# Alignment distances with the context rows on the partitions, and one transfer per lane and direction

**Trace summary.** One profiled execution on the slowest core, in us unless ns is written; L12 is line 12 of the kernel. 1 busy time (PEld: TensorE's weight loads), 2 busy tenths in 40 slices (PEclk: granted clock), 3 DMA queues, 4 the chain that ended last, 5 costly groups with the idle time before them and its releaser, 6 DMA issues.

```text
span 343.5 us, 5533 instructions; the slowest of 8 cores (339.4 to 343.5 us)
## 1 busy us (share of the span) xinstructions
PE 234.2 (68%) x1805; PEld 188.8 (55%) x1805; DVE 217.2 (63%) x1125; ACT 98.2 (29%) x288; POOL 26.7 (8%) x67
## 2 busy tenths in 40 slices
PE   5999999999999998889960000000260569899972
PEld 4856668899899776685840000000250239799751
DVE  0376753545343676464476999999999887553554
ACT  0467840522211778433333000000000001231660
POOL 2000001000003520101102000000000000002500
PEclk9999999999999999999995555555585557999997
DMA  7998999400005900000000000000100000000000
GB/s 171 293 325 271 294 319 310 103 0 2 0 2 158 309 26 0 3 2 0 3 2 10 17 7 1 1 0 2 27 16 0 0 1 2 0 2 1 1 2 8
DMA packets 11999, 23.09 MB, mean 67 GB/s; under 512 B 3385, under 2 KB 5569, under 8 KB 11586
## 3 DMA queue, kind: packets, MB, share of 16 engines
q1 hardware_dynamic: 11970, 22.73, 22.3%
HBM read 22.04 MB, written 0.07 MB: 64 GB/s over the span
## 4 chain that ended last, share of the span: by engine, by line
PE 49%; DVE 33%; issue 8%; ACT 4%; DMA 2%; POOL 2%; SPq 0%; POOLq 0%; DVEq 0%; ACTq 0%
PE bank L293 7%; PE bank L688 7%; DVE arena L1203 7%; DVE best L1199 6%; PE bank L353 6%; DVE best L1193 5%; PE bank L674 4%; PE bank L369 4%; DVE arena L1374 3%; PE bank L565 3%; PE bank L1466 2%; PE bank L391 2%; ACT probs L446 2%; PE bank L1477 2%; DMA arena<-w_wk 2%
## 5 line engine op out<-in xcount | busy, mean ns | idle before, releaser
L293 PE MATMUL bank<-ident 128*128 128x128 f32 x332 | 47.8, 303 | 72.0 <-DVE arena L1203 69.9
L293 PEld LDWEIGHTS bank<-ident 128*128 128x128 f32 x332 | 44.9, 215 | 73.4 <-issue 70.3
L353 PE MATMUL bank<-work 128*128 128x256 f32 (+1 forms) x160 | 31.8, 391 | 0.0
L1193 DVE TENSOR_TENSOR best<-arena 64x16 f32<-64x16 f32 x158 | 26.7, 169 | 7.9 <-DMA arena<-arena 2.1
L688 PE MATMUL bank<-xnT,arena 128*128 128x256 f32 x128 | 29.2, 381 | 0.6 <-DVE work L755 0.6
L1203 DVE TENSOR_TENSOR_SCAN arena<-best,arena 64x17 f32<-64x17 f32 x158 | 29.2, 185 | 0.1
L446 ACT ACTIVATE probs<-logit,nmx 128x256 f32<-128x256 f32 x48 | 24.0, 501 | 16.6 <-DVE nmx L487 16.6
L286 POOL TENSOR_TENSOR rstd<-ve,neghalf 128x2 f32<-128x2 f32 (+1 forms) x8 | 5.2, 646 | 273.0 <-DVE ve L277 273.0
L353 PEld LDWEIGHTS bank<-work 128*128 128x128 f32 (+1 forms) x160 | 23.0, 188 | 5.8 <-issue 2.9
L688 PEld LDWEIGHTS bank<-xnT,arena 128*128 128x128 f32 x128 | 23.7, 190 | 4.0 <-DVE work L755 1.0
L369 PE MATMUL bank<-ident,probs 128*128 128x128 f32 x160 | 22.6, 278 | 3.4 <-ACT probsT L456 1.7
(11 more groups left out here) (290 smaller groups left out, 398.3 us busy)
## 6 DMA issues: line engine op xcount, KB each, us to landing
arena<-w_g SPq DMA_DIRECT2D x1, 2176.0 KB, 13.9
arena<-w_u SPq DMA_DIRECT2D x1, 2176.0 KB, 19.0
arena<-w_d SPq DMA_DIRECT2D x1, 2176.0 KB, 23.7
arena<-w_w SPq DMA_DIRECT2D x1, 2048.0 KB, 18.3
arena<-w_gate SPq DMA_DIRECT2D x1, 1792.0 KB, 14.0
arena<-w_up SPq DMA_DIRECT2D x1, 1792.0 KB, 18.6
arena<-w_wk SPq DMA_DIRECT2D x1, 512.0 KB, 5.9
arena<-w_wq SPq DMA_DIRECT2D x1, 512.0 KB, 8.5
```

The costliest lines, as they stand in the source:

```text
L293: pe.matmul(bk[:, 0:P], ident[:, :], ident[:, :], start=True, stop=True)
L353: last = pe.matmul(scores_at[u % 4][:, n * S:(n + 1) * S], qh, kh, start=True, stop=True)
L1193: dve.tensor_tensor(best[:, s % 2, 1:BW], cost3[:, s, 1:BW], cost3[:, s, 0:W], ALU.min).then_inc(sm_["best_ready"], 1)
```

**Timings so far.**

| | before |
|---|---|
| time, median of 3 runs (range) | 345.59 us (345.31 to 345.61) |
| profiled execution, span of the slowest core | 343.5 us |
| busy share: PE, DVE, ACT, POOL | 68%, 63%, 29%, 8% |
| normalised x written (DVE L280) | 170.68 to 171.28 us |
| first distance product to last correction | 172.75 to 182.56 us |
| first of the 158 steps | 184.60 us |
| start to start of two steps | 0.42 us |
| 158 steps end | about 251 us |

**Reference program.**

```python
def _pairwise_euclidean(a, b):            # a: context 256 x 128, b: layernorm(x) 256 x 128
    aa = jnp.sum(a * a, axis=-1)[:, None]
    bb = jnp.sum(b * b, axis=-1)[None, :]
    return jnp.sqrt(jnp.maximum(aa + bb - 2.0 * (a @ b.T), 0.0))
...
r = d_ij + jnp.minimum(jnp.minimum(up, left), diag)    # the cost recurrence over D, 256 x 256
```

**Change tried.** The distances are made with the 128 context rows of a direction on the 128 partitions, and the 256 columns in the free dimension, in the natural order. The product takes the context, scaled by -2 ahead of time, as weights; the norms of x are added to it in the same accumulation, by a product of ones with the squares of the transposed x; the norms of the context are a scalar per partition. x is transposed twice, each tile into two banks, one copy for VectorE and one for ScalarE. The square root is taken per direction, on 128x256. A transfer per lane and direction then writes 128 runs of 16 numbers from 128 partitions into one partition of `dskew`; direction 0 goes from SyncE's queue, direction 1 from ScalarE's. The small tables `to_lane` and `column`, the padded copies of x and two memsets at the start are gone.

```diff
         def small_act(act):
             ...
             act.activation(sqc[:, :], CX[:, :], ACT.Square).then_inc(sm_["sqc_ready"], 1)
+            for d in range(NDIR):
+                act.mul(m2c[:, d * HR:(d + 1) * HR], CX[:, d * S:d * S + HR], -2.0).then_inc(sm_["m2c_ready"], 1)
 
         def small_pe(pe):
 
             pe.wait_ge(sm_["sqc_ready"], 1)
-            for r, half, d in quarters:
-                o = d * S + half * DQ
-                last = pe.matmul(bY[r:r + LANES, 0:DQ], ones[:, 0:LANES], sqc[:, o:o + DQ], start=True, stop=True)
+            for d in range(NDIR):
+                last = pe.matmul(bY[:, d:d + 1], sqc[:, d * S:d * S + HR], ones[:, 0:1], start=True, stop=True)
             last.then_inc(sm_["aa_full"], 1)
...
         def dist_pe(pe):
-            ln_pe(pe, 4, bT[1], 13, 2)
-
-            pe.wait_ge(sm_["norms_ready"], T)
-            for t in range(T):
-                for r, half, d in quarters:
-                    i = t * NDIR + d
-                    last = pe.matmul(bT[0][r:r + LANES, 0:W], pk_["to_lane"][:, i * LANES:(i + 1) * LANES],
-                                     norms[:, i * W:(i + 1) * W], start=t == 0, stop=t == T - 1)
-            last.then_inc(sm_["bb_full"], 1)
-            pe.wait_ge(sm_["xf_ready"], NDIR)
-            for c in range(W):
-                for r, half, d in quarters:
-                    o = d * 2 * S + c
-                    i = d * S + half * DQ
-                    last = pe.matmul(bS[c // 8][r:r + LANES, (c % 8) * DQ:(c % 8 + 1) * DQ],
-                                     XN2[:, o:o + (LANES - 1) * W + 1:W], CX[:, i:i + DQ], start=True, stop=True)
-                if c % 8 == 7:
-                    last.then_inc(sm_["d_full"], 1)
+            nt = LN_TILES[4]
+            keep_warm(pe, bT[1], 13)
+            for t in range(nt):
+                pe.wait_ge(sm_["xn_ready"], sum(LN_TILES[:4]) + t + 1)
+                v = xn[:, t * D:(t + 1) * D]
+                pe.transpose((bLN, bY)[t][:, 0:P], v, ident[:, :]).then_inc(sm_["xnT_full"], 1)
+                pe.transpose(bO[t][:, 0:P], v, ident[:, :]).then_inc(sm_["xnT_again"], 1)
+            keep_warm(pe, bT[1], 2)
+            pe.wait_ge(sm_["m2c_ready"], NDIR)
+            for t in range(nt):
+                lo, hi = t * P, (t + 1) * P
+                pe.wait_ge(sm_["xf_ready"], t + 1)
+                for d in range(NDIR):
+                    pe.matmul(bS[d][:, lo:hi], m2c[:, d * HR:(d + 1) * HR], xnT[:, lo:hi], start=True, stop=False)
+                pe.wait_ge(sm_["sqx_ready"], t + 1)
+                for d in range(NDIR):
+                    last = pe.matmul(bS[d][:, lo:hi], ones[:, 0:P], sqx[:, lo:hi], start=False, stop=True)
+                    if t == nt - 1:
+                        last.then_inc(sm_["d_full"], 1)
...
         def dist_dve(dve, link):
             ln_dve(dve, link, 4)
             for t in range(T):
-
-                dve.wait_ge(sm_["sqx_ready"], t + 1)
-                dve.tensor_scalar(norms[:, t * NDIR * W:(t + 1) * NDIR * W], pk_["column"], sums[:, t:t + 1], None,
-                                  ALU.mult).then_inc(sm_["norms_ready"], 1)
-            dve.wait_ge(sm_["xnT_full"], 5)
-            dve.tensor_copy(XN2[:, 0:S], bLN[:, 0:S]).then_inc(sm_["xf_ready"], 1)
-            dve.tensor_copy(XN2[:, 2 * S:3 * S], bLN[:, 0:S][:, ::-1]).then_inc(sm_["xf_ready"], 1)
-            dve.wait_ge(sm_["bb_full"], 1)
-            link(dve.tensor_tensor(v3(wsum, DQ), aaq[:, :].unsqueeze(1).to_broadcast([P, W, DQ]),
-                                   bT[0][:, 0:W].unsqueeze(2).to_broadcast([P, W, DQ]), ALU.add))
-            for k in range(NDC):
-                a = d2[:, k * DCW:(k + 1) * DCW]
-                dve.wait_ge(sm_["d_full"], k + 1)
-                link(dve.scalar_tensor_tensor(out=a, in0=bS[k][:, :], scalar=-2.0,
-                                              in1=wsum[:, k * DCW:(k + 1) * DCW], op0=ALU.mult, op1=ALU.add))
-                dve.tensor_scalar(a, a, 0.0, None, ALU.max).then_inc(sm_["d_pos"], 1)
-
-            for k in range(NDC):
-                a, y, t = (v[:, k * DCW:(k + 1) * DCW] for v in (d2, dinv, dtmp))
-                dve.wait_ge(sm_["d_inv"], k + 1)
+                dve.wait_ge(sm_["xnT_full"], XNT4 + t)
+                dve.tensor_copy(xnT[:, t * P:(t + 1) * P], (bLN, bY)[t][:, 0:P]).then_inc(sm_["xf_ready"], 1)
+            for d in range(NDIR):
+
+                dve.wait_ge(sm_["d_full"], d + 1)
+                src = bS[d][:, 0:S]
+                dve.tensor_scalar(d2[:, d * S:(d + 1) * S], src[:, ::-1] if d else src, aa[:, d:d + 1], 0.0,
+                                  ALU.add, ALU.max).then_inc(sm_["d_pos"], 1)
+
+            for d in range(NDIR):
+                a, y, t = (v[:, d * S:(d + 1) * S] for v in (d2, dinv, dtmp))
+                dve.wait_ge(sm_["d_inv"], d + 1)
                 link(dve.tensor_tensor(t, a, y, ALU.mult))
                 link(dve.scalar_tensor_tensor(out=a, in0=t, scalar=-0.5, in1=y, op0=ALU.mult, op1=ALU.mult))
-                n = W // NDC
-                dve.scalar_tensor_tensor(out=dnat.rearrange("p (i c) -> p c i", c=BW)[:, 1 + k * n:1 + (k + 1) * n, :],
-                                         in0=a.rearrange("p (c i) -> p c i", i=DQ), scalar=1.5,
-                                         in1=t.rearrange("p (c i) -> p c i", i=DQ), op0=ALU.add,
+                dve.scalar_tensor_tensor(out=dnat[:, d * S:(d + 1) * S], in0=a, scalar=1.5, in1=t, op0=ALU.add,
                                          op1=ALU.mult).then_inc(sm_["d_done"], 1)
...
-        def skew(eng):
+        def skew(eng, d):
 
             eng.wait_ge(sm_["dpad_set"], 1)
-            eng.wait_ge(sm_["d_done"], NDC + 1)
+            eng.wait_ge(sm_["d_done"], d + 1)
             for n, (lo, hi) in enumerate(SKEW):
                 for k in range(lo, hi):
-                    eng.dma_start(dskew[k:Q:LANES, LAG * k * BW:(LAG * k + DQ) * BW], dnat[k:Q:LANES, :]) \
-                        .then_inc(sm_[f"skew{n}"], 16)
-            for k in range(K):
-                eng.dma_start(dskew[k:Q:LANES, (LAG * k + DQ) * BW:(LAG * k + HR) * BW], dnat[Q + k:2 * Q:LANES, :]) \
-                    .then_inc(sm_["lower"], 16)
+                    lane = d * LANES + k
+                    rows = v3(dskew, BW)[lane:lane + 1, LAG * k:LAG * k + HR, 1:BW]
+                    eng.dma_start(rows, dnat[:, d * S + k * W:d * S + (k + 1) * W]).then_inc(sm_[f"skew{n}"], 16)
...
-            skew(sp)
+            skew(sp, 0)
...
             dist_act(act)
+            skew(act, 1)
             l3_context_act(act)
```

More of the change, by code:

```diff
@@ L59 @@
 for _n, _w in (("flag", 2), ("dpad", BW), ("final", K), ("turn", K), ("lane_j", W), ("label", RW),
-               ("eye", NSEG), ("conv", 2), ("row_j", S), ("to_lane", T * NDIR * LANES), ("column", NDIR * W)):
+               ("eye", NSEG), ("conv", 2), ("row_j", S)):
     PACK[_n] = (PACKED, PACKED + _w)
@@ L131, in build @@
         at[:] = N0, N0 + N1
-        dnat = take(HR // 2 * BW)
         seg = take(K * SEGW)[0:Q]
@@ L143, in build @@
         jrow_at = take(SR)[0:Q]
-        XN2 = sb("XN2", [P, NDIR * 2 * S])
         sqc = sb("sqc", [P, NDIR * S])
-        norms = sb("norms", [P, T * NDIR * W])
-        aaq = sb("aaq", [P, HR // 2])
+        sqx = sb("sqx", [P, S])
+        m2c = sb("m2c", [P, NDIR * HR])
+        aa = sb("aa", [P, NDIR])
+        dnat = sb("dnat", [P, NDIR * S])
         best = sb("best", [Q, 2, BW])
@@ L204, in build @@
             f2_logit f2_exp f2_coef f2_cT f2_cTc f2_up f2_hidA f2_hidD f2_down f2_acc f2_y
-            half_ready bias3_ready x_out f2_diff sqc_ready aa_full xf_ready sqx_ready norms_ready bb_full
+            half_ready bias3_ready x_out f2_diff xnT_again sqc_ready m2c_ready aa_full xf_ready sqx_ready
             d_full d_pos d_ln d_inv d_done best_ready
-            tables_set pads_set dpad_set lower
+            tables_set pads_set dpad_set
             forward seg_in seg_last span_ready seg_full looked on_ready on_turned
@@ L261, in build @@
         LN_TILES = [T] * 5 + [1] * 3
+        XNT4 = 5
         def ln_dve(dve, link, n):
@@ L303, in ln_act_copy @@
         def ln_act_copy(act, n):
-            act.wait_ge(sm_["xnT_full"], n + 1)
+            act.wait_ge(sm_["xnT_full"], n + 1 if n < 4 else n + T)
             cols = LN_TILES[n] * P
@@ L1044, in f1_dve @@
             add_y(dve, link).then_inc(sm_["x_done"], 1)
[L1053 to L1059, removed]
+        d2, dinv = probsT[:, :, :].rearrange("p a b -> p (a b)"), logit[:, :, :].rearrange("p a b -> p (a b)")
+        dtmp = cx[:, 0:NDIR * S]
         cost3 = cost.rearrange("p (s c) -> p s c", c=BW)
         seg4 = seg.rearrange("p (k t c) -> p k t c", t=SR + 1, c=BW)
-        quarters = [(32 * (2 * half + d), half, d) for half in range(2) for d in range(NDIR)]
         def small_act(act):
@@ L1081, in small_dve @@
             dve.wait_ge(sm_["aa_full"], 1)
```

(58 more changed lines are left out.)

**After the run.** New time over old: 1.0255, so slower.

The kernel after takes 354.14 us (median of 4, 353.92 to 355.1) against 345.45 us before: ratio 1.0255, 95% interval 1.0242 to 1.0268, slower by 8.7 us. The forecast was 341.2 us. The profiled execution has a span of 353.3 us (343.5 before). In some executions the cores of a die are granted a lower clock and the time is longer (one of the kernel before took 364.7 us with two cores at 0.77, the others at 0.84 to 0.85): the ratios here go by fast runs alone, and the medians 350.44 and 346.94 further on include one slow run each (350.43 and 346.81 without it).

What follows compares the result with a forecast made beforehand. VectorE was taken to bound a serial chain from normalised x to the first table step; 345.6 us, less 4.7 for the distance stage, plus 0.3 for lane 10, gave 341.2 us, range 339.9 to 344.6.

Steps and rivals of the forecast that it cites:

- The distance stage is a serial chain whose saving moves the end: From normalised x (171.04 us) to first table step (184.60): savings move the end if later steps get lanes in time.
- 4.7 us from narrower and fewer passes: Distance stage: fewer VectorE passes, each 256 wide, finish direction 1 at 177.9 us, 4.7 us before the old 182.56.
- The products indeed gained little: Distance stage: the products don't gain, ending near 174.0 us, where the 64 small ones gave their first half before.
- A pair of lanes takes 0.4 us on 16 engines: Lane transfers: 128 packets each, a pair needing 0.4 us on 16 engines, under the 0.84 us of two steps.
- The price of 24.5 ns per packet: Lane transfers: packet cost of 24.5 ns, from 7.9% of 16 engines for 16 us, by 825 packets.
- Two queues issue a pair in about 0.5 us, and the stall for lane 10 (first used at step 12) is 0.3 us: Lane transfers: two queues keep the old pace; lane 10, wanted 5.1 us after lane 0, costs 0.3 us.
- The strongest way to end slower: Lane transfers at 1.2 us a pair: lane 10 7 us late at step 12, giving 347.9 us; chance of slower 0.11.
- the chance of 0.11: Whole kernel: the chance given to ending slower, beside 0.84 for faster and 0.05 for within 0.2%.
- ScalarE held by its issues costs nothing: ScalarE's queue: held by its transfer issues for 8 us, with nothing urgent until the steps end.

**Why the prediction was wrong.**

It forecast 341.2 us and measured were 354.14 us. The main cause: each new transfer writes one lane of one direction, 128 pieces of 64 bytes, into one partition. Such pieces drain at 5.2 ns each in the mean, 0.67 us per transfer, 1.34 us per pair (one lane in both directions), while the table wants a pair every 0.84 us. VectorE waited 14.7 us for lanes instead of 2.05. With the pieces sent to 128 different partitions and nothing else changed the kernel took 343.0 us; with the same bytes in a quarter of the pieces, 343.2 us; with the old transfers behind the new arithmetic, 341.9 us.

**The distance stage is a serial chain whose saving moves the end: right.** With the old transfers behind the new arithmetic the time fell by 3.6 us, and 0.6 us more was lost to a fill of GpSimd that this run added beside xn.

**4.7 us from narrower and fewer passes: nearly right, 4.30 measured.** Xn to last correction is 7.57 us after 11.87. The products indeed gained little: from the start of xn to the first pass over distances 3.21 us after 3.49. The passes of VectorE on 128x256 took 0.42 us where 0.37 was assumed, and the last one 0.42 where the permuted output on twice the width took 1.07. The closeness is in part luck: the first pass came 0.4 us sooner after xn than assumed, and the part from there to the last correction took 4.36 us where 3.6 was assumed.

**A pair of lanes takes 0.4 us on 16 engines: this is the step that failed.** A pair took 1.34 us, more than the 0.84 us of two steps and not less. The price of 24.5 ns per packet was worked out from the share of engine time in the stretch where the kernel before gathers its finished segments. Two things were wrong with it. First, there each transfer reads one partition per direction and writes pieces of 340 bytes into 64 different partitions; the new transfers go from 128 partitions into one. A row of the same sort of transfer has to have the same sort of target too. Second, an engine's share says how long packets occupied it and not when their writes arrived: in the kernel after it was only 25% from 180 to 186 us, 9.9 ns a packet, well under the price assumed, while the transfers issued in that stretch landed 9.5 us later. 64-byte pieces to 128 partitions landed 1.8 us after issue (343.0 us); where they went into one partition they drained at 5.2 ns each, 12 GB/s.

**Two queues issue a pair in about 0.5 us, and the stall for lane 10 (first used at step 12) is 0.3 us: too low by some 0.8 us.** The issues came every 0.63 to 0.64 us on each queue, and with the pieces spread over 128 partitions the later waits still made 1.1 us. The load of 0.39 us that it was priced from was among the shortest of its kind (the first 16 loads of that queue took 0.36 to 12.6 us to issue, 0.58 in the median).

**The strongest way to end slower was "the small packets, or the issue of both queues, take 1.2 us a pair", 347.9 us.** The small packets were the right part of it, and the pace was near (1.34 us). The sum behind it was too low because it let lane 0 land on time, as if the lanes came in order and each alone. Measured was a first wait of 5.31 us. Direction 1's first transfer, issued 1.26 us after direction 0's, landed 5.1 us after its issue. With all transfers from one queue, where it was issued right behind direction 0's, the first wait was 3.24 us. The landings weren't even either: the 22 transfers that step 12 needs were complete 18.5 us after the first landing, where an even pace gives 14.0. The records don't tell why. The waits came to 14.7 us instead of about 9. And the chance of 0.11 was too small, because nothing in the rows bounded the price at a single target.

**ScalarE held by its issues costs nothing: right.** It was held for 10.08 us, and the stretch behind the 158 steps took 91.57 us after 91.82.

**Which targets hold one another up.** With direction 1's pieces in partitions 64 to 79 in place of 32 to 47, direction 0's staying in 0 to 15, the pace went from 0.67 to 0.44 us per transfer and the time to 346.9 us. So the pieces of the two directions, which travel together here, hold one another up more in 0 to 15 and 32 to 47 than in 0 to 15 and 64 to 79. A pair still takes 0.88 us there, above the issue pace of 0.65, and no run moved neighbouring lanes of one direction apart. With the pieces end to end and aligned to 64 bytes the pace was 0.55 us and the time 350.4 us. With all transfers from one queue it was 0.82 us (0.76 to 0.79 on the other cores) and 358.1 us. Which limit remains once directions are parted, and why one queue drains more slowly than two, is open.

**What to carry to other kernels.**

When a transfer is turned so that many partitions write small pieces into one, price it by the number of pieces that meet at one target, and not by bytes or by the engines' share: 128 pieces of 64 bytes took 0.67 us here, and 32 pieces of 256 bytes, or 128 pieces to 128 partitions, took no more than the issue of 0.35 us. A low share of the transfer engines is no proof that the data has arrived (25% here, with landings 9.5 us after issue); look at the time from issue to landing, and see whether it grows from transfer to transfer. If consumers take the data in a fixed rhythm, compare the pace of landings with that rhythm before a layout that saves arithmetic is taken. The mean pace was still too kind here, with several transfers under way at once (18.5 us for the 22 transfers that step 12 needs, where it gives 14.0): what counts is when the last one of the group is down.

**What the runs showed of the hardware.**

- Landing lagged far behind the engines' records. In the kernel after, for six microseconds 2473 packets took 9.9 ns each at a 25% share while landing went from 2.3 to over 9 us; then the share went to 186% and the rate from 24 to 11 GB/s. With a single queue the backlog was there (landing 9.4 us in the median) at a mean of 10.4 ns a packet.
- 64-byte pieces into one partition: 5.2 ns each at a spacing of 68 bytes, 4.3 ns end to end and aligned.
- One queue drained at 0.82 us per transfer (0.76 to 0.79 on the other cores), two at 0.67 (0.65 to 0.69 on all cores), with the same pieces and targets, and the single queue's longest issue took 3.7 us.
- The two 128x128 passes of VectorE that write xn took 1.22 us in place of 0.61 while GpSimd filled 128x1088 numbers for 1.00 us beside it.
